# Second-expert rows: an indirect, skipping write back to the token's place instead of plain writes of whole steps

## The diff under test

The partial rows no longer have a region of their own in `rowsH`: the table has one row for each token. A half-step's rows that wait for a second expert are written by an indirect DMA to the token's row; rows that are finished or padding have an out-of-bounds index and are skipped. The write is issued by GpSimd instead of SyncE, and waits until the write of the half-step before it has landed. It stands after the weight chunks 8 and 9 (first half) and after chunks 10 and 11 (second half). The gather now uses the token number as its index, so the arithmetic that built a source index for it on VectorE goes. The last step writes no partial rows.

```diff
-    rowsH = dt("rowsH", [TC + NS * SLOT, D], F32, kind="Internal").ap()
+    rowsH = dt("rowsH", [TC, D], F32, kind="Internal").ap()
...
-        for s in range(NS):
-            part = rowsH[TC + s * SLOT:TC + (s + 1) * SLOT, :].rearrange("(p k) d -> k p d", k=2)
-            for sub in range(2):
-                sp.wait_ge(yy_ok, 8 * s + (6 if sub == 0 else 8))
-                sp.dma_start(out=part[sub], in_=accS[2 * (s % 2) + sub][:]).then_inc(d_pw[sub], 16)
-        for sub in range(2):
-            sp.wait_ge(d_pw[sub], 16 * NS)
...
         def rows(s):
             if s:
-                for sub in range(2):
-                    po.wait_ge(d_pw[sub], 16 * s)
+                po.wait_ge(d_pw, 32 * s)
             if s >= 2:
                 po.wait_ge(of_act, 2 * (s - 1))
             for sub in range(2):
                 b = 2 * (s % 2) + sub
                 po.indirect_dma_start(
-                    out=accS[b][:], out_offset=None, in_=rowsH[0:TC + s * SLOT, :],
-                    in_offset=bass.IndirectOffsetOnAxis(one(srcU, 2 * s + sub), 0),
-                    bounds_check=row_max, oob_is_err=False).then_inc(d_ag[b], 16)
+                    out=accS[b][:], out_offset=None, in_=rowsH,
+                    in_offset=bass.IndirectOffsetOnAxis(one(recU, 4 * (2 * s + sub)), 0),
+                    bounds_check=tok_max, oob_is_err=False).then_inc(d_ag[b], 16)
+
+        def partial(s, sub):
+
+            po.wait_ge(yy_ok, 8 * s + (6 if sub == 0 else 8))
+            if s or sub:
+                po.wait_ge(d_pw, 16 * (2 * s + sub))
+            po.indirect_dma_start(
+                out=rowsH, out_offset=bass.IndirectOffsetOnAxis(one(recU, 4 * (2 * s + sub) + 1), 0),
+                in_=accS[2 * (s % 2) + sub][:], in_offset=None,
+                bounds_check=tok_max, oob_is_err=False).then_inc(d_pw, 16)
...
-            for c in range(6, NCH):
+            for c in range(6, FT + NYC):
                 next_weight(c)
+
+            if s + 1 < NS:
+                partial(s, 0)
+            for c in range(FT + NYC, NCH):
+                next_weight(c)
+            if s + 1 < NS:
+                partial(s, 1)
         for sub in range(2):
             finished(NS - 1, sub)
         po.wait_ge(d_so, 32 * NS)
+        po.wait_ge(d_pw, 32 * (NS - 1))
...
-            for sub in range(2):
-                c = 2 * s + sub
-                dv.scalar_tensor_tensor(out=jnk4[:, col(sub, E)], in0=thr4[:], scalar=one(recS, 4 * c + 1), in1=dOff[:],
-                                        op0=ALU.is_le, op1=ALU.mult, accum_out=one(adjS, c)).then_inc(rc_ch, 1)
-            dv.wait_ge(rc_ch, 4 * s + 3)
-            dv.tensor_tensor(out=srcF[:, 2 * s:2 * s + 2], in0=adjS[:, 2 * s:2 * s + 2],
-                             in1=recS[:, 8 * s + 1:8 * s + 6:4], op=ALU.add).then_inc(rc_ch, 1)
-            dv.tensor_copy(out=recU[:, 8 * s:8 * s + 8], in_=recS[:, 8 * s:8 * s + 8])
-            dv.wait_ge(rc_ch, 4 * s + 4)
-            dv.tensor_copy(out=srcU[:, 2 * s:2 * s + 2], in_=srcF[:, 2 * s:2 * s + 2]).then_inc(rc_ok, 1)
+            dv.wait_ge(rc_ch, s + 1)
+            dv.tensor_copy(out=recU[:, 8 * s:8 * s + 8], in_=recS[:, 8 * s:8 * s + 8]).then_inc(rc_ok, 1)
```

More of the change, by code:

```diff
@@ L41 @@
 REG = 2048
-FIRST = 4096.0
 TABR = 22272
@@ L86, in build @@
     e2048 = A("e2048", [P, E], F32)
-    thr4 = A("thr4", [P, E], F32)
-    dOff = A("dOff", [P, E], F32)
     thrS = A("thrS", [P, E * 8], F32)
@@ L92, in build @@
     tokS = A("tokS", [P, NTOK], F32)
-    tokBS = A("tokBS", [P, NTOK], F32)
     onesE = A("onesE", [P, E], F32)
@@ L128, in build @@
     geS = A("geS", [P, 1], F32)
-    dfS = A("dfS", [P, 2], F32)
     w12S = A("w12S", [P, 2], F32)
@@ L200, in build @@
     rowU = at("rowU", o190 + 3072, [P, NS], U32)
[L201 to L204, removed]
     recS = at("recS", 56 * KB, [P, NS * 8], F32)
@@ L236, in build @@
     d_ag = [S(f"d_ag{i}") for i in range(4)]
-    d_pw = [S(f"d_pw{i}") for i in range(2)]
+    d_pw = S("d_pw")
     d_so = S("d_so")
@@ L419, in pool_program @@
                          op0=ALU.is_equal).then_inc(k_const, 1)
[L420 to L424, removed]
         po.memset(thrS[:, 0:1], -1.0).then_inc(k_const, 1)
-        po.wait_ge(k_const, 13)
+        po.wait_ge(k_const, 10)
         po.tensor_scalar(out=identf[:], in0=identf[:], scalar1=0.0, scalar2=None,
                          op0=ALU.is_equal).then_inc(k_const, 1)
-        tab_max, row_max = (po.to_reg(v - 1) for v in (TABR, TC + NS * SLOT))
+        tab_max = po.to_reg(TABR - 1)
         def load(n):
@@ L848, in choose @@
             dv.tensor_copy(out=recT[:, 8 * t:8 * t + 5:4], in_=one(tokS, t).broadcast_to([P, 2]))
[L849 to L852, removed]
+            for c, later in ((1, geS), (2, ltS), (5, ltS), (6, geS)):
+                dv.scalar_tensor_tensor(out=one(recT, 8 * t + c), in0=later[:], scalar=BIG,
+                                        in1=one(tokS, t), op0=ALU.mult, op1=ALU.add)
             dv.wait_ge(rt_ch, n + 6)
@@ L865, in place @@
             dv.tensor_tensor(out=ohsum[:], in0=ohsum[:], in1=ohB[:], op=ALU.add).then_inc(os_ok, 1)
-            dv.wait_ge(rp_ch, 3 * t + 1)
+            dv.wait_ge(rp_ch, 2 * t + 1)
             dv.scalar_tensor_tensor(out=jnkS[:, col(2, E)], in0=oh1S[:], scalar=1.0, in1=posE[:], op0=ALU.mult, op1=ALU.mult,
@@ L870, in place @@
                                     accum_out=one(ridF, 2 * t + 1)).then_inc(rp_ch, 1)
[L871 to L880, removed]
+            dv.wait_ge(rp_ch, 2 * t + 2)
+            dv.tensor_copy(out=ridU[:, 2 * t:2 * t + 2], in_=ridF[:, 2 * t:2 * t + 2]).then_inc(ri_ok, 1)
         for i in range(NTOK + 2):
@@ L978, in step_rows @@
                              in1=rec2S[:, 16 * s + 8:16 * s + 16], op=ALU.min).then_inc(rc_ch, 1)
-            dv.wait_ge(rc_ch, 4 * s + 1)
-            for sub in range(2):
-                c = 2 * s + sub
-                dv.scalar_tensor_tensor(out=jnk4[:, col(sub, E)], in0=thr4[:], scalar=one(recS, 4 * c + 1), in1=dOff[:],
-                                        op0=ALU.is_le, op1=ALU.mult, accum_out=one(adjS, c)).then_inc(rc_ch, 1)
-            dv.wait_ge(rc_ch, 4 * s + 3)
-            dv.tensor_tensor(out=srcF[:, 2 * s:2 * s + 2], in0=adjS[:, 2 * s:2 * s + 2],
-                             in1=recS[:, 8 * s + 1:8 * s + 6:4], op=ALU.add).then_inc(rc_ch, 1)
-            dv.tensor_copy(out=recU[:, 8 * s:8 * s + 8], in_=recS[:, 8 * s:8 * s + 8])
-            dv.wait_ge(rc_ch, 4 * s + 4)
-            dv.tensor_copy(out=srcU[:, 2 * s:2 * s + 2], in_=srcF[:, 2 * s:2 * s + 2]).then_inc(rc_ok, 1)
-        dv.tensor_scalar(out=dOff[:, 1:E], in0=blkS[:, 0:E - 1], scalar1=float(SLOT), scalar2=-float(REG),
-                         op0=ALU.mult, op1=ALU.add).then_inc(tb_ch, 1)
-        dv.wait_ge(tb_ch, 16)
+            dv.wait_ge(rc_ch, s + 1)
+            dv.tensor_copy(out=recU[:, 8 * s:8 * s + 8], in_=recS[:, 8 * s:8 * s + 8]).then_inc(rc_ok, 1)
         step_rows(dv, 0)
@@ L1003, in dve_program @@
                          in1=b3(cpS[:], 1, vw), op=ALU.add).then_inc(tb_ch, 1)
-        dv.wait_ge(tb_ch, 17)
+        dv.wait_ge(tb_ch, 16)
         dv.tensor_copy(out=widU[:, NCH:], in_=widF[:, NCH:]).then_inc(wi_ok, 1)
@@ L1079, in pe_program @@
     def pe_program(pe):
-        pe.wait_ge(k_const, 14)
+        pe.wait_ge(k_const, 11)
         pe.wait_ge(k_ones, 3)
```

## The computation

```python
x = layernorm(x + attn(x))            # retention attention, 2048 wide
scores = sigmoid(x @ Wg.T) + bias     # 8 experts
top2, weights = top_k(scores, 2), normalised
g = silu(x @ W1[e].T) * (x @ W3[e].T) * weight[token, e]
out[token] = sum over its two experts of (g @ W2[e].T)
x = layernorm(x + out)
```

## Where the time went without the edit

| | |
|---|---|
| median of 3 runs | 2406.35 us (2403.7 to 2436.16) |
| profiled execution, its time | 2387.41 us |
| its span on the slowest core (core 7) | 2385.8 us |
| TensorE busy | 2078.2 us (87%) |
| VectorE / ScalarE / GpSimd busy | 762.9 / 537.8 / 568.6 us |
| granted TensorE clock, die 0 / die 1 | 0.939 / 0.935 |
| moved by DMA | 341.10 MB |
| on the chain that ended last: `accS<-rowsH,srcU` | 11% |

### Its profile

One profiled execution on the slowest core, in us unless ns is written; L12 is line 12 of the kernel. 1 busy time (PEld: TensorE's weight loads), 2 busy tenths in 40 slices (PEclk: granted clock), 3 DMA queues, 4 the chain that ended last, 5 costly groups with the idle time before them and its releaser, 6 DMA issues.

```text
span 2385.8 us, 35191 instructions; the slowest of 8 cores (2324.5 to 2385.8 us)
## 1 busy us (share of the span) xinstructions
PE 2078.2 (87%) x13326; PEld 1234.7 (52%) x13326; DVE 762.9 (32%) x2152; ACT 537.8 (23%) x689; POOL 568.6 (24%) x663
## 2 busy tenths in 40 slices
PE   5799999999999799975897997989688878799996
PEld 2334444444444344434565674666456556567764
DVE  0000242474488255553231321222122222222231
ACT  1111110110121144440222222222122222123233
POOL 2111000000001011115333442433233333244330
PEclk9899999999999899996999998878889899899998
DMA  9999644434325954436669398989897989832110
GB/s 157 161 171 168 101 70 71 71 62 71 62 36 102 207 180 157 168 128 134 150 146 199 122 195 175 234 186 234 184 226 203 226 210 230 181 125 72 37 70 37
DMA packets 98612, 341.10 MB, mean 143 GB/s; under 512 B 44176, under 2 KB 44176, under 8 KB 70032
## 3 DMA queue, kind: packets, MB, share of 16 engines
q0 software_dynamic: 84144, 247.91, 54.1%
q1 hardware_dynamic: 14304, 90.94, 10.2%
HBM read 827.62 MB, written 122.41 MB: 398 GB/s over the span
## 4 chain that ended last, share of the span: by engine, by line
PE 62%; DMA 18%; issue 6%; DVE 6%; ACT 4%; POOL 2%; another core or an unknown queue 1%; DVEq 0%; ACTq 0%; POOLq 0%; SPq 0%
PE ps L1099 26%; PE ps L1270 21%; DMA accS<-rowsH,srcU 11%; PE ps L1288 10%; DMA xring<-xpre 3%; DMA weS<-wxT 2%; PE ps L1257 1%; DVE xsS L892 1%; ACT xbS L653 1%; PE ps L1198 1%; DMA rowsH<-accS 1%; DMA woS<-woT 1%; ACT L656 1%; DVE xbS L919 1%
## 5 line engine op out<-in xcount | busy, mean ns | idle before, releaser
L1270 PE MATMUL ps<-xTS,weS 128*128 128x256 bf16 x5888 | 701.5, 282 | 69.4 <-issue 63.7
L1099 PE MATMUL ps<-xT,wring 128*128 128x512 bf16 x3072 | 689.5, 383 | 22.3 <-DMA wring<-wqT 13.1
L1270 PEld LDWEIGHTS ps<-xTS,weS 128*128 128x128 bf16 x5888 | 590.5, 101 | 181.9 <-issue 94.6
L1099 PEld LDWEIGHTS ps<-xT,wring 128*128 128x128 bf16 x3072 | 297.4, 99 | 389.0 <-issue 48.1
L1288 PE MATMUL ps<-weS,gTS 128*128 128x512 bf16 x1472 | 363.8, 404 | 32.0 <-DMA weS<-wxT,widU 22.1
L480 POOL DMA_INDIRECT weS<-wxT,widU x264 | 262.3, 994 | 370.2 <-PE ps L1270 151.7
L1019 DVE TENSOR_TENSOR gTS<-silS,ps 128x256 bf16<-128x256 f32 x184 | 77.5, 421 | 591.0 <-ACT silS L672 551.5
L1288 PEld LDWEIGHTS ps<-weS,gTS 128*128 128x128 bf16 x1472 | 147.4, 103 | 208.6 <-issue 86.5
L1198 PE MATMUL ps<-woS,yS 128*128 128x512 bf16 x1024 | 229.2, 382 | 16.6 <-DMA woS<-woT 15.5
L1029 DVE SCALAR_TENSOR_TENSOR accS<-ps,recS,accS 128x512 f32<-128x512 f32 x184 | 135.4, 750 | 325.0 <-DMA accS<-rowsH,srcU 152.1
L698 ACT ACTIVATE sqJ<-accS 128x2048 bf16<-128x2048 f32 x46 | 87.9, 1910 | 498.8 <-DVE accS L1029 383.5
(11 more groups left out here) (183 smaller groups left out, 1230.5 us busy)
## 6 DMA issues: line engine op xcount, KB each, us to landing
rowsH<-accS SPq DMA_DIRECT2D x46, 1024.0 KB
xring<-xpre POOLq DMA_DIRECT2D x48, 512.0 KB, 8.5
wring<-wvT POOLq DMA_DIRECT2D x32, 512.0 KB, 5.2
xsS<-xtm SPq DMA_DIRECT2D x16, 1024.0 KB, 6.4
rowsH<-xsS SPq DMA_DIRECT2D x16, 1024.0 KB, 5.5
wring<-wqT POOLq DMA_DIRECT2D x24, 512.0 KB, 5.1
weS<-wxT POOLq DMA_DIRECT2D x12, 1024.0 KB
xT<-xfm POOLq DMA_DIRECT2D x16, 512.0 KB, 34.0
```

The lines of the kernel that those rows point to most:

```text
L1099: mm = pe.matmul(out=ps[bank][:], lhsT=ring[n % NWR][:, kt * P:(kt + 1) * P], rhs=xk(c, kt), start=(kt == 0), stop=(kt == KT - 1))
L1270: mm = pe.matmul(out=ps[HB[m % 3]][:, w * SLOT:(w + 1) * SLOT], lhsT=weS[ft][:, o:o + P], rhs=xTS[:, col(kt, SLOT)], start=(kt == 0), stop ...
```

## Expected

Up to about 2100 us, nearly full DMA engines and the accS gather queued behind weight chunks hold TensorE; afterwards TensorE bounds. 15 us off and 10 us on give 2400 us, range 2366 to 2430.

## Timing with the edit

Slower: a run takes 0.8% more time than it did.

The changed kernel takes 2432.17 us (median of 10 runs), the kernel before 2413.71 us (median of 10 runs beside it). The medians hold some executions in which one die ran at a lower clock; without these the ratio is 1.008, with a 95% interval of [1.0046, 1.0115]: about 19 us slower. The profiled execution took 2431.15 us; the mean of its eight core spans is 2388.3 us, against 2361.9 us before (2345.8 to 2429.6 against 2324.5 to 2385.8).

A forecast was written before the change was run, and what follows sets the result against it.

The forecast's parts named there:

- The gain from smaller traffic: In the 13 or so full early steps, skipped rows save about 34 us of DMA time, counted as 15 us off.
- stand behind weights, not behind stores: In the early expert steps, the long waits for the accS gather come from queued weight chunks; limits the saving to 15 us.
- The cost of the new order: In GpSimd's queue at seven expert changes, stores delay the next gather: 3 us net each, 20 us at most, 10 counted.
- the gather of 19.7 us: accS gather placed in the step after the next expert's first chunks load; VectorE waited 5.5 us, so no slack there.
- The rival that was named: At each expert change, store lands after all chunks; 6 us or more idle TensorE, lower clock, 2445 us; slower: chance 0.11.

## Review

### Why the prediction was wrong

**The main cause.** The change makes the kernel 0.8% slower because it moves the store of partial rows from SyncE's DMA queue into GpSimd's, behind the weight chunks of the next expert, while the next step's gather may be issued only after that store has landed. With nothing changed but this place, that is with the old plain stores of all rows issued by GpSimd at the new points, the kernel took 1.0133 times its time before (interval [1.0053, 1.0213]), about 32 us. TensorE's idle time in the seven first steps of a new expert rose with it from 106 to 147 us, as the mean of cores 4 to 7, which set the time.

**The gain from smaller traffic** was put at 15 us. That there is one is shown in the mean of the core spans: with stores of 35% of the rows by SyncE it was 17 us below the kernel before, with stores of all rows by SyncE 4 us above it. In the time of the slowest core it was 3 us against the kernel before (two executions), and about 14 us against the kernel that stores all rows in the same way, if each is taken against the kernel before in its own set. So 15 us is neither shown nor excluded. That the long gather waits "stand behind weights, not behind stores" was too narrow: in the first steps of a new expert, from its issue to VectorE's first use of it, the gather took 26 us with 35% of the rows stored by SyncE against 32 us with all of them (mean of cores 4 to 7), so the stores stretch the backlog that it waits for.

**The cost of the new order** was put at 3 us for each of seven changes of expert, counted as 10 us in all, for "a store's landing and a new issue of 1 us". This is the step that failed. Its mechanism was right and its size was not: instead of 10 us the order costs about 32 us with all rows. With few rows it is 26 to 53 us, if the kernel without a wait between the stores (2411.7 to 2438.6 us) is set against the one with 35% of the rows stored by SyncE (2385.3 and 2386.7 us, taken as 2386). At each change TensorE stood idle 5.7 us longer with the plain stores issued by GpSimd (mean of cores 4 to 7), not 3 us, and 3 us at seven changes would already have been 21 us.

The prediction read the step from the wrong gather. It took the gather of 19.7 us, for which VectorE waited 5.5 us, for the one behind the last chunk of a new expert; that one took 34.5 us, VectorE waited 20.3 us for it and TensorE 10.2 us. In the changed kernel the first store waits out this backlog (30.0 us), the second store (12.9 us) and the gather (6.7 us) follow, and the gather was issued 44.6 us after the first store. At this place on core 7 VectorE waited 17.9 us and TensorE 13.9 us, so only part of the 30.0 us is new; before, the gather itself had waited for the backlog.

The sum holds within its uncertainty: about 32 us on, 3 to 14 us off, 18 to 29 us slower; measured are 19 us.

**The rival that was named** (the store lands only after the whole backlog, GpSimd stands still meanwhile, and each change costs 6 us or more of idle TensorE at a lower clock; 2445 us) is what happened, at about half of its price in time. Its idle time is near what the plain stores issued by GpSimd show (5.7 us); the clock fell little (die medians of the mean granted clock 0.939 and 0.935 before, 0.935 and 0.934 after). It was given a chance of 0.11, though the profile of before already held what was needed: a gather behind a new expert's last chunks that took 34.5 us to land.

**What was not the cause.** The second store's wait for the first, as far as the time goes: without it the second store was issued 31 us earlier, the gather behind it could be issued no earlier, and the kernel took 1.0143 times its time before; only cores 0 to 3, which do not set the time, became shorter, by 25 us. The indirect, skipping form of the store is not needed for the loss: the plain one in the same place, with all rows, is as slow. GpSimd's issue time, 44.5 us in all for 44 stores, does not make it either: with both stores issued ahead of weight chunks 8 to 11, still indirect and still by GpSimd, the gather was again issued without waiting for a store on core 7, and the kernel was at 1.0056 of its time before ([0.9985, 1.0126]).

A plain store by SyncE did not have this wait. In the kernel before, SyncE issued the two stores ahead of the gather of 34.5 us at 1649.2 and 1657.7 us, among the new expert's last seven chunks (issued from 1646.2 to 1658.8 us), and GpSimd issued that gather 0.27 us after it came to it, at 1671.75 us. While both queues had work, from 1661 to 1668 us, they moved (packets, MB, share of 16 engines):

```profile
1649.21 8.85 SPq L399 DMA_DIRECT2D rowsH<-accS  x2
...
q0 software_dynamic: 140, 0.99, 66.6%
q1 hardware_dynamic: 127, 1.02, 35.5%
```

So SyncE's second store had landed within 14 us of its issue; issued by GpSimd at the same change of expert, it held the gather back until 46 us after its issue (1678.73 to 1725.17 us, 35.7 us of it waiting). The Trainium skill, page "DMA: Bandwidth & Descriptors", section "SWDGE vs HWDGE vs iDMA", says that each DMA engine serves the queue that GpSimd fills and the one that SyncE fills in turn; the trace agrees (0.99 against 1.02 MB in these 7 us). The Trainium skill, the same page, section "Issuing engines are not separate DMA queues", says that issuing from several engines at once saves only the time of issuing. Here the measurement decides against it: the issuing engine, with its place in that engine's queue, was worth 1.33%.

**Left open.** With 35% of the rows, cores 4 and 5 were not shorter in the profiled execution, core 5 in the other one neither, while the others were. On core 5 the wait ahead of the transposes fell (98.0 to 70.7 us), but the idle time ahead of `hidden`'s matmuls rose from 51.5 to 123.1 us. The same is seen in the kernel with the stores ahead of the chunks, which moves as little as the changed one and is not faster than the kernel before: on core 7 the first fell from 87.1 to 73.9 us and the second rose from 69.4 to 110.1 us. What is waited for there, the profile does not name and no run separates. Nor is it shown why in the changed kernel cores 0 to 3, unlike the others, lose most in the other steps (39 to 57 us of idle TensorE).

### What to carry to other kernels

Before a transfer is moved to another issuing engine, count what that engine's queue holds at that moment: the transfer lands after all of it, here 30 us for the first of two stores, and 45 us until the gather could follow. Who waits for the landing decides whether it matters; a store that releases a gather belongs on a queue without prefetches, or ahead of them. A saving in bytes that one queue gives can be less than the place in another queue costs, so price both from the stretch in which they act.

### What the runs showed of the hardware that was not expected

- A store that was issued 31 us earlier into a queue with a backlog landed no earlier (gather issued at 1721.79 us against 1721.09 us).
- Queues of two issuing engines were served evenly: while both had work, GpSimd's moved 0.99 MB and SyncE's 1.02 MB in 7 us, though GpSimd's held a backlog of weight chunks.
- Storing 35% of the rows in place of all of them shortened six cores by 41 to 49 us (about 10 us of it between the sets) and core 5 not at all. There the idle time of TensorE moved from the transposes to `hidden`'s matmuls (51.5 to 123.1 us), with no cause named by the profile.
